# Layer-2 weights of an interaction network loaded in three stages, and one store moved behind the loads of a unit

**Profiler page.** One profiled execution on the slowest core, in us unless ns is written; L12 is line 12 of the kernel. 1 busy time (PEld: TensorE's weight loads), 2 busy tenths in 40 slices (PEclk: granted clock), 3 DMA queues, 4 the chain that ended last, 5 costly groups with the idle time before them and its releaser, 6 DMA issues.

```text
span 152.5 us, 2114 instructions; the slowest of 8 cores (150.2 to 152.5 us)
## 1 busy us (share of the span) xinstructions
PE 145.1 (95%) x512; PEld 94.5 (62%) x512; DVE 124.1 (81%) x136; ACT 111.4 (73%) x322; POOL 124.1 (81%) x102
## 2 busy tenths in 40 slices
PE   6969998889999999999999999999999999999974
PEld 5754544356556664766478648854776478677773
DVE  2188798899969499569999999799979983999650
ACT  3037735464685998699999898989997989796410
POOL 1765452999999699878999999999999999999000
PEclk9999999999999999999999999999999999999995
DMA  4668399998885899999437993995289321000000
GB/s 27 191 129 254 62 216 290 298 230 266 193 238 225 232 220 261 322 244 294 157 120 209 270 283 141 189 267 180 87 239 222 142 92 46 3 0 4 0 0 0
DMA packets 15822, 26.08 MB, mean 171 GB/s; under 512 B 2242, under 2 KB 4418, under 8 KB 15810
## 3 DMA queue, kind: packets, MB, share of 16 engines
q1 hardware_dynamic: 14722, 24.23, 55.9%
q10 hardware_dynamic: 576, 1.19, 2.9%
q0 software_dynamic: 512, 0.53, 2.4%
HBM read 21.87 MB, written 0.92 MB: 149 GB/s over the span
## 4 chain that ended last, share of the span: by engine, by line
PE 73%; DMA 11%; POOL 5%; SPq 4%; issue 3%; DVE 3%; ACT 0%; DVEq 0%; POOLq 0%
PE banks L795 14%; PE banks L791 14%; PE banks L792 14%; PE banks L770 14%; PE banks L785 12%; DMA roll<-rows 5%; DMA gathered<-in_table,idx 4%; POOL gathered L265 3%; SPq L321 2%; POOL rest L275 2%; PE banks L894 2%; DMA ids_sb<-in_ids 1%; PE banks L767 1%; PE banks L801 1%; SPq L328 1%
## 5 line engine op out<-in xcount | busy, mean ns | idle before, releaser
L275 POOL TENSOR_TENSOR rest<-feat,part 128x512 fp32r<-128x512 f32 x80 | 107.0, 1373 | 3.4 <-ACT part L605 3.1
L442 DVE TENSOR_TENSOR feat<-banks,roll 128x1024 f32<-128x1024 f32 x64 | 75.2, 1214 | 7.4 <-ACT banks L625 6.5
L605 ACT ACTIVATE part<-feat 128x1024 fp32r<-128x1024 f32 (+1 forms) x62 | 55.4, 914 | 8.9 <-POOL rest L275 4.6
L791 PE MATMUL banks<-part,w_part 128*128 128x512 f32 x100 | 45.8, 458 | 0.0
L795 PE MATMUL banks<-rest,w_part 128*128 128x512 f32 x100 | 39.7, 429 | 0.2 <-DVE rest L450 0.2
L792 PE MATMUL banks<-part,w_rest 128*128 128x512 f32 x100 | 39.6, 396 | 0.0
L646 ACT ACTIVATE banks<-banks,consts_sb 128x64 f32<-128x64 f32 x104 | 30.2, 303 | 0.0
L770 PE MATMUL banks<-feat,w_sb 128*128 128x512 f32 x64 | 29.1, 595 | 1.1 <-DVE feat L410 1.1
L785 PE MATMUL banks<-feat,w_whole 128*128 128x512 f32 x50 | 25.5, 592 | 0.0
L265 POOL DMA_INDIRECT gathered<-in_table,idx x16 | 15.7, 982 | 10.9 <-DMA gathered<-in_table,idx 6.5
L795 PEld LDWEIGHTS banks<-rest,w_part 128*128 128x128 f32 x100 | 18.7, 188 | 8.5 <-issue 2.2
(11 more groups left out here) (63 smaller groups left out, 77.1 us busy)
## 6 DMA issues: line engine op xcount, KB each, us to landing
roll<-rows SPq DMA_DIRECT2D x56, 256.0 KB, 6.1
xa<-x SPq DMA_DIRECT2D x12, 256.0 KB, 2.5
same<-rows SPq DMA_DIRECT2D x7, 256.0 KB
x_sides<-rows SPq DMA_DIRECT2D x14, 128.0 KB, 5.7
wt_sb<-in_wt SPq DMA_DIRECT2D x2, 512.0 KB, 7.6
rows<-gathered SPq DMA_DIRECT2D x7, 128.0 KB, 2.8
feat<-in_w ACTq DMA_DIRECT2D x1, 704.0 KB
feat<-in_w1ab SPq DMA_DIRECT2D x1, 512.0 KB
```

The source lines that it names most:

```text
L275: nc.gpsimd.tensor_tensor(rest[:, k], feat2[:, q], part[:, k].bitcast(F32), ALU.subtract).then_inc(s_rest_pool, 1)
L442: nc.vector.tensor_tensor(feat2[:, tiles], xa_ps[:, i].unsqueeze(1).to_broadcast([P, GROUP, N]), roll[:, u % ROLL_SLOTS, g * GROUP:(g + 1) ...
L605: nc.scalar.activation(part[:, first:last + 1], feat2[:, tiles[0]:tiles[-1] + 1], ACT.Copy).then_inc(s_part, len(tiles))
L791: nc.tensor.matmul(ps, w2_part[:, w], part[:, k], start=start, stop=False)
```

**Starting point.**

- time, median of 3 runs: 154.49 us (153.87 to 158.24)
- the profiled execution: 154.3 us
- its span, slowest core (core 3): 152.5 us; cores 150.2 to 152.5
- granted TensorE clock of core 3: 0.987; others 0.996 to 1.000
- TensorE busy: 145.1 us (95%)
- VectorE busy: 124.1 us (81%)
- GpSimd busy: 124.1 us (81%)
- ScalarE busy: 111.4 us (73%)
- chain that ended last: TensorE 73%, DMA 11%, GpSimd 5%, SyncE's queue 4%

**Task.**

```python
e = jnp.stack([tbl_f[ids[:, f]] for f in range(32)], axis=1)     # (512, 32, 64)

def cin_layer(h, h0, W, b):
    Wr = W.reshape(W.shape[0], h.shape[1], h0.shape[1])
    return relu(einsum('bhd,bmd,ohm->bod', h, h0, Wr) + b[None, :, None])

x1 = cin_layer(e, e, W1, b1)            # 128 outputs of 32x32 pairs
x2 = cin_layer(x1[:, :64], e, W2, b2)   # 128 outputs of 64x32 pairs
z = sum(concatenate([x1[:, 64:], x2], axis=1), axis=-1)          # (512, 192)
h = concatenate([z, dense_ctx], axis=1)
h = relu(h @ W_top1 + b_top1); h = relu(h @ W_top2 + b_top2)
y = h @ W_top3
```

**Change tried.** ScalarE's queue held all layer-2 weight loads right behind the first two gathers of unit 0. Now six tiles of `w2_raw` and `spread` are issued behind its `same` copy, `w2_whole` behind the first roll copy, and the last five tiles of `w2_raw`, with a semaphore of their own, behind the second. The rounding of these five (ScalarE) stands behind all four roll copies, their split (VectorE) behind the fourth pair of products, and TensorE waits for it later. SyncE stores unit 3 behind all loads of unit 1.

```diff
             load_same(1)
             load_roll(1, 0)
-            store(3)
             load_roll(1, 1)
             load_sides(1)
+            store(3)
...
             split_w2(0, FIRST_SPLIT)
-            split_w2(FIRST_SPLIT, T2 - NWF)
             products2(0, 0)
             products2(0, 1)
             products2(0, 2)
+            products2(0, 3)
+            split_w2(FIRST_SPLIT, T2 - NWF)
             split_w1x(1)
-            products2(0, 3)
             products2(0, 4)
...
-            act.dma_start(w2_raw, w2[:, NWF:]).then_inc(s_w2, 16)
-            act.dma_start(spread_sb[:], spread).then_inc(s_spread, 16)
-            act.dma_start(w2_whole[:], w2[:, 0:NWF]).then_inc(s_w2_whole, 16)
             act.wait_ge(s_picked, 1)
             nc.scalar.activation(same[:, 0], same_ps, ACT.Copy).then_inc(s_first_same, 1)
+            act.dma_start(w2_raw[:, 0:FIRST_SPLIT], w2[:, NWF:NWF + FIRST_SPLIT]).then_inc(s_w2, 16)
+            act.dma_start(spread_sb[:], spread).then_inc(s_spread, 16)
...
             copy_roll(0, first_roll[:, 0:GROUP])
+            act.dma_start(w2_whole[:], w2[:, 0:NWF]).then_inc(s_w2_whole, 16)
             act.wait_ge(s_pair1, made1(0, 1))
             copy_roll(1, first_roll[:, GROUP:2 * GROUP])
+            act.dma_start(w2_raw[:, FIRST_SPLIT:], w2[:, NWF + FIRST_SPLIT:]).then_inc(s_w2_second, 16)
             round_far(0)
             act.wait_ge(s_w2, 16)
             round_w2(0, FIRST_SPLIT)
-            round_w2(FIRST_SPLIT, T2 - NWF)
             relu1(0)
...
             copy_roll(3, last_roll)
+            act.wait_ge(s_w2_second, 16)
+            round_w2(FIRST_SPLIT, T2 - NWF)
...
             layer2(0, mults2(0)[1:step_of(0, 5)])
-            pe.wait_ge(s_w2_rest, 2)
+            pe.wait_ge(s_w2_rest, 1)
             layer2(0, mults2(0)[step_of(0, 5):step_of(0, FIRST_TILES)])
...
             layer1(1, MULT1[T1:])
+            pe.wait_ge(s_w2_rest, 2)
```

More of the change, by code:

```diff
@@ L193, in build @@
         s_zeros, s_pick, s_pick_ready, s_picked, s_spread = sem("s_zeros"), sem("s_pick"), sem("s_pick_ready"), sem("s_picked"), sem("s_spread")
-        s_blank, s_w1x_part = sem("s_blank"), sem("s_w1x_part")
+        s_blank, s_w1x_part, s_w2_second = sem("s_blank"), sem("s_w1x_part"), sem("s_w2_second")
         s_rows_part, s_row_part, s_row_rest, s_rows_rest = sem("s_rows_part"), sem("s_row_part"), sem("s_row_rest"), sem("s_rows_rest")
```

**Effect.** Slower: a run takes 1.4% more time than it did.

| | before | after |
|---|---|---|
| undisturbed runs | 153.87 to 154.64 us (5); a sixth, of 158.24 us, is not in the ratio | 155.87, 155.93, 156.47, 158.10 us |
| ratio after / before | | 1.0136, 95% interval 1.0082 to 1.0191 |
| profiled execution, time | 154.3 us | 155.93 us |
| its span, slowest core | 152.5 us (core 3) | 154.1 us (core 0) |
| TensorE, busy | 145.1 us | 146.1 us |

The change made the kernel 1.4% slower; 153.8 us was forecast, in a range up to 155.1 us.

What follows compares the result with a forecast made beforehand. TensorE was taken to bound the kernel, without a gap worth naming from 32 us; 0.7 us of its 1.56 us idle before that would be gained, none later, giving 153.8 us, range 152.8 to 155.1 us.

Steps and rivals of the forecast that it cites:

- What TensorE idles ahead of 32 us is all there is to gain.: TensorE before 32 us: the change can gain only its idle time there, 1.56 us; 0.7 us gained was forecast.
- The sum of 1.56 us: TensorE's idle time before 32 us, 0.48 + 0.57 + 0.51 us, each time behind a product of unit 1 on VectorE.
- third wait: Last of TensorE's three waits before 32 us, 0.51 us, taken to stand behind a product of unit 1 on VectorE.
- The gather of unit 2 lands 1.5 to 2.5 us sooner, and unit 1's loads with it.: SyncE's queue: unit 2's gather, 6.06 us in flight, and unit 1's same tile and rolls land 1.5 to 2.5 us sooner.
- VectorE's 1.24 us of waits for late tiles go, and pay for the 0.82 us of the moved split.: VectorE ahead of unit 1's first product: 1.24 us of waits vanish, the second split adds about 0.82 us; product ends near 26.4 us.
- The weights land in time; the strongest way to the other side is that they land after 15.5 us, and the time is 155.5 us.: First weight piece, requested 1.8 us later: if after 15.5 us, unit 0's relu slips 1 us or more; no own chance given.
- the named risk: First weight piece lands after 15.5 us, delaying ScalarE's rounding, unit 0's relu and VectorE's chain by 1 us or more.
- The price of 155.5 us: Kernel time forecast if the first weight piece lands after 15.5 us and unit 0's relu slips 1 us or more.
- The issues on ScalarE cost it nothing.: ScalarE's queue: the DMA issues run while its copies do, at no cost.

**Why the prediction was wrong.**

**The main cause.** Two costs in front of TensorE's full stretch, which ends the kernel. First, unit 0's relu comes late because ScalarE first waits for a weight piece that is now requested 1.8 us later (0.58 us in the mean of the cores, 1.15 and 1.94 us on the two slowest). Second, the second split of the weights, moved into VectorE's chain, keeps TensorE waiting 0.74 us ahead of unit 1's first layer-1 multiply. Call "the stretch" the time between the far multiplies of units 0 and 1, the multiplies with `w1x_split` that end layer 1 of a unit. It grew from 15.20 to 16.51 us in the mean; what follows it lasts 120.2 us before and 120.1 after. The slowest cores set the time. They are now cores 0 and 7, with spans of 154.1 and 154.0 us and the two longest waits for the piece, 1.82 and 2.61 us; their far multiplies of unit 1 start at 33.48 and 34.31 us, where the latest was 32.21 us before. Core 0 lost 0.74 us more to late tiles of unit 1 and core 7 0.92 us more to a fallen clock.

**"What TensorE idles ahead of 32 us is all there is to gain."** Held in the main: what follows the stretch took as long as before, though TensorE did idle 0.8 us once near the end. The sum of 1.56 us was too large. Its third wait stood behind a split on VectorE and not a product, and 0.28 us of it TensorE waits ahead of the second group of multiplies on every core; core 3's stretch was 16.39 us and the others' mostly 14.99 us, so 1.40 us could be won there. Of that only 0.8 us could show in the span of the slowest core, by my estimate, as core 1 stood next to it at 151.7 us.

**"The gather of unit 2 lands 1.5 to 2.5 us sooner, and unit 1's loads with it."** Wrong in its sign, and the first step that failed. The gather was in flight 4.73 to 6.06 us before, on the seven cores whose chain shows it, and 5.56 to 7.73 us after, longer on each of them. SyncE started unit 1's loads at 15.99 us in the mean of the cores before and at 16.99 us after. The late piece was asked for at 10.3 us and the gather at 10.7 us, so the change put 0.5 MB beside the gather instead of ahead of it. The piece came slowly too: its 384 KB took 4.9 to 6.4 us to land on the four cores where the trace has it, and 3.9 to 4.6 us where it was requested early in the changed kernel. On core 0, from 10 to 16 us, DMA moved 223 GB/s before and 137 GB/s after. On one chip, with all weights requested early the loads started at 15.40 us in the mean, with all requested late at 17.02 us, and with only the first piece early at 14.54 us: in these runs fewer bytes in the way helped when they were asked for ahead of the gather, and not when they were asked for beside it.

In windows of 1 us (start:end, length, TensorE busy, granted clock, DMA share, GB/s), core 0 before, then after:

```profile
10.00:11.00 1.00, 1.00 (x6) 1.00 1.00 357
11.00:12.00 1.00, 1.00 (x5) 1.00 0.91 309
12.00:13.00 1.00, 1.00 (x3) 1.00 1.27 282
```

```profile
10.00:11.00 1.00, 1.00 (x6) 1.00 0.23 69
11.00:12.00 1.00, 1.00 (x6) 1.00 0.92 104
12.00:13.00 1.00, 1.00 (x4) 1.00 0.64 97
```

The DMA engines are nearly idle at first. From 11 to 12 us they are as busy as before (0.92 against 0.91) with a third of the bytes, and from 12 to 13 us half as busy with a third. Why they move so little in that time no run shows.

**"VectorE's 1.24 us of waits for late tiles go, and pay for the 0.82 us of the moved split."** Wrong where it counts, and the second step that failed. Those waits were core 3's, the slowest in the profile of before; core 1 lost 0.29 us, and on the other six cores TensorE's only wait around unit 1's layer-1 multiplies was 0.28 us and VectorE had none ahead of its products. There the moved split had nothing to fall into. With only the order of rounding and split changed, the stretch was 15.72 to 15.76 us on all six cores at full clock, against 14.99 us; with the split on GpSimd in the changed kernel it was 14.99 us again on the core whose weights came nearly in time.

**"The weights land in time; the strongest way to the other side is that they land after 15.5 us, and the time is 155.5 us."** The third step that failed, and the named risk was the case. The piece lands late enough for ScalarE to wait 0.26 to 2.61 us on all eight cores. About 0.7 us of a wait is free, as ScalarE had half of its rounding (0.7 us) less to do ahead of the relu; the rest goes on in full: 1.82 us of wait made the relu 1.15 us later, 2.61 us made it 1.94 us later. Moving the loads 1.8 us later in the kernel before, and nothing else, gave waits of 0.22 to 2.71 us and spans 1.1 to 1.8 us longer. With the first piece alone requested early again in the changed kernel, no core waited for it and the relu came 0.50 to 0.54 us after its multiply, as before. The price of 155.5 us, 1 us over the kernel before, was too low for the 155.87 to 158.10 us that were measured: it has no term for the split.

**"The issues on ScalarE cost it nothing."** Held where it counts: a roll copy and its DMA issue start together, at 12.28 us on core 0. ScalarE's copy of `w1x_sum` started 0.29 us late behind an issue, and nothing waited for it.

**The store.** Moved alone, it left the stretch at 14.99 to 15.01 us on all cores and gave 153.69 us in its one execution without slowed cores. No share of it in the loss is seen.

Open: how much of the ratio each cause makes in the kernel's time, as the experiments settle the stretch and not the time; and the upper end of the changed kernel's runs (158.1 us), which no profile caught. With the first weight piece requested early in the changed kernel, GpSimd's subtractions held up VectorE's small split for up to 3.98 us on three cores. No trace of the changed kernel shows that, but its split stands as late.

**What to carry to other kernels.**

Before a load is moved later to make room, look at what stands behind its consumer in that engine's order: here a rounding that TensorE needed only at its fifth tile held up the relu that everything needed. Read a wait on all cores, not on the slowest: the idle time that was to pay for the moved work existed in full on one core in eight. A request moved to the moment of the transfer that it was to make room for ran beside it here, and both came late.

**What the runs showed of the hardware.**

VectorE's splits, which have two operands in SBUF, were held up by GpSimd's subtractions, on two cores for a whole row of them: with the first weight piece requested early in the changed kernel, the 64x128 split took 3.98 us beside three subtractions that took 3.74 us, and 0.35 us without them. On a third core of that kernel it took 1.25 us. With all weight loads issued at their old place in the changed kernel, one core's 128x640 split took 2.06 us instead of 0.82 and ended in the middle of the row, whose three subtractions took 4.41 us instead of 3.74: there both sides lost. Products that read one operand from PSUM ran beside GpSimd's subtractions at 1.21 to 1.23 us, as without them. The Trainium skill, "SBUF — State Buffer", section "Who interferes with whom", says that a VectorE instruction with two SBUF inputs contends with a GpSimd instruction that reads SBUF. The trace agrees. On the core with 3.98 us VectorE waited for three in a row, though its own record began 0.08 us ahead of the first.

TensorE lost its clock behind a wait. On core 7 of the changed kernel it waited 1.76 us for the relu, and the granted clock fell to 0.50, the 1.2 GHz level, for the next 3 us; on core 0, where it waited 0.97 us, the clock stayed at 1.00. With the first piece requested early, the core that waited 4.39 us had the clock at 0.50 for 6 us. Windows of core 7 of the changed kernel, in the form used above:

```profile
17.00:18.00 1.00, 0.13 (x1) 1.00 0.65 250
18.00:19.00 1.00, 0.11 (x1) 0.84 0.59 205
19.00:20.00 1.00, 1.00 (x3) 0.50 0.52 76
20.00:21.00 1.00, 1.00 (x3) 0.50 1.06 281
21.00:22.00 1.00, 1.00 (x3) 0.50 1.03 231
22.00:23.00 1.00, 1.00 (x4) 0.96 0.64 45
```

The pair of multiplies that took 1.13 us on core 0 took 2.07 us, and VectorE's first products of layer 2 wait for that pair:

```profile
18.89 2.07 PE L846 MATMUL banks<-x,spread_sb 128*128 128x512 f32 x2 [1.76 <-ACT x L641]
```

```profile
21.00 4.62 DVE L442 TENSOR_TENSOR feat<-banks,roll 128x1024 f32<-128x1024 f32 x4 [1.75 <-PE banks L846]
```

Its stretch is 18.58 us: 15.72 us with the split, 1.94 us for the relu, and 0.92 us that are left. These 0.92 us are the slow pair: VectorE's products start 2.83 us behind the relu's start on core 7 and 1.89 us behind it on core 3, and from there to unit 1's far multiply both cores take 13.31 us. No run took the drop away by itself.
